# Three matmul passes over a 512-column block made as six over half a block

## The edit

`three_passes` makes the passes over the two halves of the block, one half after the other, each with its own weight load. When a triple both opens and closes its bank (all up triples), all three passes are split, and the first half is finished before the second begins. In a down triple the pass that opens the bank and the one that closes it stay whole, and the others are split. The wait for the low part of the up weights in block 0 now stands before the third half pass.

```diff
--- before.py
+++ after.py
@@ -577,11 +577,28 @@
         @block.tensor
         def _(pe):
             def three_passes(out, w_hi, w_lo, v_hi, v_lo, first=True, last=True, up_lo_pieces=0):
-                nc.tensor.matmul(out, w_hi, v_hi, start=first, stop=False)
-                nc.tensor.matmul(out, w_hi, v_lo, start=False, stop=False)
-                if up_lo_pieces:
-                    pe.wait_ge(up_lo_s, up_lo_pieces)
-                return nc.tensor.matmul(out, w_lo, v_hi, start=False, stop=last)
+
+                if first and last:
+                    for h in range(2):
+                        part = half(h)
+                        nc.tensor.matmul(out[:, part], w_hi, v_hi[:, part], start=True, stop=False)
+                        nc.tensor.matmul(out[:, part], w_hi, v_lo[:, part], start=False, stop=False)
+                        if up_lo_pieces and h == 0:
+                            pe.wait_ge(up_lo_s, up_lo_pieces)
+                        done = nc.tensor.matmul(out[:, part], w_lo, v_hi[:, part], start=False, stop=True)
+                    return done
+                if first:
+                    nc.tensor.matmul(out, w_hi, v_hi, start=True, stop=False)
+                for h in range(2):
+                    part = half(h)
+                    if not first:
+                        nc.tensor.matmul(out[:, part], w_hi, v_hi[:, part], start=False, stop=False)
+                    nc.tensor.matmul(out[:, part], w_hi, v_lo[:, part], start=False, stop=False)
+                    if not last:
+                        done = nc.tensor.matmul(out[:, part], w_lo, v_hi[:, part], start=False, stop=False)
+                if last:
+                    done = nc.tensor.matmul(out, w_lo, v_hi, start=False, stop=True)
+                return done
 
             def modulated(b):
                 nc.tensor.matmul(mod_ps[b], mod_w[:], xy[:, tok(b)], start=True, stop=True).then_inc(mod_mm, 1)
```

## The program it belongs to

```python
def modulate(x, y, weight):                       # x (64, 32, 128), y (64, 128)
    ys = y / sqrt(128)
    d = rsqrt(einsum('bi,io->bo', ys * ys, weight * weight) + 1e-8)
    return einsum('bsi,io->bso', x * ys[:, None, :], weight) * d[:, None, :]

def experts(x, t):                                # 2048 tokens of 128 features
    shared = sum(silu(x @ s_w1[e].T) * (x @ s_w3[e].T) @ s_w2[e].T for e in range(2)) / 2   # 256 wide
    s = sigmoid(concat([x, t]) @ W_router.T)      # 8 experts
    picked = top_k(s + router_bias, 2)
    gates = s[picked] / (sum(s[picked]) + 1e-9)
    routed = sum(gelu(x @ r_w1[e].T) @ r_w2[e].T * gates_full[:, e] for e in range(8))      # 128 wide
    return (shared + routed) / 4

x = x + modulate(x, cond, weight)
x = x + experts(x, cond)
```

## Where the time went without the edit

| what | value |
| --- | --- |
| time, median of three runs | 96.66 us |
| the profiled execution: its own time, its span | 96.4 us, 93.9 us |
| TensorE matmuls, busy | 89.4 us, 419 records |
| TensorE weight loads, busy | 73.0 us, 419 records, 188 ns for one of 128 x 128 |
| VectorE, ScalarE, GpSimd, busy | 72.3, 67.5, 43.7 us |
| VectorE from 30 to 40 us, busy | 9.58 of 10 us |
| chain that ended last | TensorE 93%, VectorE 3% |
| waits of TensorE that are listed | 1.2 us at the start for VectorE, 0.6 us for ScalarE |
| granted TensorE clock | 1.0 of full speed in every slice |

### Profiler output for the unedited kernel

One profiled execution on the slowest core, in us unless ns is written; L12 is line 12 of the kernel. 1 busy time (PEld: TensorE's weight loads), 2 busy tenths in 40 slices (PEclk: granted clock), 3 DMA queues, 4 the chain that ended last, 5 costly groups with the idle time before them and its releaser, 6 DMA issues.

```text
span 93.9 us, 1336 instructions
## 1 busy us (share of the span) xinstructions
PE 89.4 (95%) x419; PEld 73.0 (78%) x419; DVE 72.3 (77%) x129; ACT 67.5 (72%) x120; POOL 43.7 (47%) x47
## 2 busy tenths in 40 slices
PE   4997999999999999999999999999999999999980
PEld 4986666888788877888888888888888888888970
DVE  1377699999639999974699969699696996789740
ACT  2664679796798649749978887787787788779600
POOL 3136999925007999784131541505505235225500
PEclk9999999999999999999999999999999999999999
DMA  2979900000000000139996866667566665600203
GB/s 45 221 256 366 381 37 0 0 0 7 0 0 0 3 0 0 31 126 332 318 295 138 214 215 187 198 193 194 195 186 194 189 200 188 249 0 0 112 0 112
DMA packets 7397, 12.64 MB, mean 135 GB/s; under 512 B 960, under 2 KB 1984, under 8 KB 7392
## 3 DMA queue, kind: packets, MB, share of 16 engines
q1 hardware_dynamic: 6960, 12.24, 42.0%
q10 hardware_dynamic: 432, 0.33, 1.1%
HBM read 11.45 MB, written 1.11 MB: 134 GB/s over the span
## 4 chain that ended last, share of the span: by engine, by line
PE 93%; DVE 3%; issue 0%; DVEq 0%
PE up_ps L580 13%; PE up_ps L584 12%; PE up_ps L581 12%; PE acc_ps L584 10%; PE acc_ps L581 10%; PE acc_ps L580 10%; PE acc_ps L592 4%; PE misc_ps L584 3%; PE misc_ps L580 3%; PE misc_ps L581 3%; PE acc_ps L757 2%; PE acc_ps L761 2%; PE acc_ps L758 2%; PE misc_ps L587 2%; PE misc_ps L675 1%; PE misc_ps L676 1%
## 5 line engine op out<-in xcount | busy, mean ns | idle before, releaser
L511 POOL TENSOR_TENSOR hid_lo<-hidden,hid_hi 128x512 fp32r<-128x512 f32 x20 | 25.9, 1298 | 38.9 <-ACT hid_hi L271 38.9
L580 PE MATMUL up_ps<-x_hi,up_hi 128*128 128x512 f32 x50 | 21.1, 423 | 0.0
L584 PE MATMUL up_ps<-x_hi,up_lo 128*128 128x512 f32 x50 | 19.8, 397 | 0.0
L581 PE MATMUL up_ps<-x_lo,up_hi 128*128 128x512 f32 x50 | 19.6, 392 | 0.0
L271 ACT ACTIVATE hid_hi<-hidden 128x512 fp32r<-128x512 f32 x28 | 17.5, 624 | 2.5 <-DVE hidden L352 2.5
L584 PE MATMUL acc_ps<-hid_hi,down_lo 128*128 128x512 f32 x40 | 15.8, 394 | 0.0
L581 PE MATMUL acc_ps<-hid_lo,down_hi 128*128 128x512 f32 x40 | 15.7, 392 | 0.0
L580 PE MATMUL acc_ps<-hid_hi,down_hi 128*128 128x512 f32 x40 | 15.6, 390 | 0.0
L339 ACT ACTIVATE up_ps<-up_ps 128x512 f32<-128x512 f32 x20 | 11.6, 582 | 5.5 <-PE up_ps L584 5.5
L352 DVE TENSOR_TENSOR hidden<-activated,up_ps 128x512 f32<-128x512 f32 x16 | 10.9, 681 | 3.6 <-ACT activated L301 2.3
L301 ACT ACTIVATE activated<-up_ps 128x512 f32<-128x512 f32 x16 | 9.5, 593 | 5.5 <-PE up_ps L584 4.0
(11 more groups left out here) (112 smaller groups left out, 148.9 us busy)
## 6 DMA issues: line engine op xcount, KB each, us to landing
gate_wide<-gate_dram SPq DMA_DIRECT2D x32, 256.0 KB, 3.7
x<-x_blocks SPq DMA_DIRECT2D x3, 256.0 KB, 4.5
out_blocks<-xy SPq DMA_DIRECT2D x3, 256.0 KB, 3.4
up_w<-w_up_routed SPq DMA_DIRECT2D x1, 512.0 KB, 6.1
down_w<-w_down_routed SPq DMA_DIRECT2D x1, 512.0 KB, 6.8
x<-x_halves SPq DMA_DIRECT2D x2, 128.0 KB, 2.6
up_w<-w_up_shared SPq DMA_DIRECT2D x1, 256.0 KB, 4.6
down_w<-w_down_shared SPq DMA_DIRECT2D x1, 256.0 KB, 5.2
```

The costliest lines, as they stand in the source:

```text
L511: return nc.gpsimd.tensor_tensor(out, full, upper, ALU.subtract)
L580: nc.tensor.matmul(out, w_hi, v_hi, start=first, stop=False)
L581: nc.tensor.matmul(out, w_hi, v_lo, start=False, stop=False)
L584: return nc.tensor.matmul(out, w_lo, v_hi, start=False, stop=last)
```

## A guess before measuring

TensorE, busy 89.4 of 93.9 us, was taken as the bound. Gains of 0.65 + 0.5 = 1.15 us (late half pitch) or 0.3 us (early) were taken as 0.8 us, giving 95.9 us, range 95.2 to 97.0 us.

## On the chip

The edit cost 1.5% of the run time.

The kernel with split passes takes 97.72 us (median of four runs, 97.58 to 98.37), the kernel before 96.7 us in the same comparison. The ratio is 1.0146, with a 95% interval of 1.0113 to 1.0179: slower by 1.4 us, where 0.8 us less was forecast. The profiled execution has a span of 95.5 us (93.9 before).

The account below looks back on a forecast made before the run.

Parts of the forecast that it names:

- TensorE is the bound: Whole kernel: TensorE busy 89.4 of 93.9 us, and the chain that ended last is 93% TensorE.
- the distance between starts is the price of a pass: TensorE passes: what one costs is its start-to-start pitch, not its listed duration.
- the whole passes' 0.232 and 0.230 us: Pitch of 512-column passes before the change: 0.232 us in the shared stage, 0.230 us in the routed stage.
- The doubt about VectorE: From 30 to 40 us: some gain may be lost where VectorE is busy 9.6 of 10 us.
- the step that took a half pass to be 0.1134 us throughout: Split triples: last block's 0.1134 us pitch makes two halves cost 0.227 us, no dearer than one whole.
- a gain of 3 to 5 ns for each split pass: Late half pitch: 0.005 us per shared pass, 0.003 us per routed pass, 0.65 + 0.5 = 1.15 us.
- The early halves at 0.115 us: Six 256-column passes from 8.85 to 9.54 us, 0.115 us each, so two halves cost 0.230 us.
- the smaller of its two gains: Early half pitch: 0.002 us per shared split pass, nothing per routed one, 0.3 us in all.
- the slower outcome: Whole kernel: ends slower if the dense row of halves can't be held for 80 us; chance 0.13.
- its strongest rival: Split stages: short pitch not held over 80 us, 0.120 us a half, 2.6 us more, 99.3 us; slower's chance 0.13.
- the 9 ns of that sentence: Slower case, all 292 split passes: 0.240 us each, 0.009 us more per pass, 2.6 us in all.

## Afterwards

### Why the prediction was wrong

**Main cause.** TensorE sets the end, and in a long dense row two half passes cost more than one whole pass: 235.5 instead of 230.0 ns in the routed stages (162 passes), 233.7 instead of 231.7 ns in the shared ones (130 passes), and the 48 half passes of the last block, whose code didn't change, went from 113.3 to 117.8 ns. That is 0.90 + 0.25 + 0.21 = 1.36 us of the 1.41 us measured; read from start to start, the routed stage grew by 1.00 us, the shared one by 0.20 us and the last 41 passes by 0.18 us. With the routed stages alone split the kernel took 97.77 us against 96.54 (ratio 1.0131), with the shared ones alone 96.83 us (1.0027); the two add up to the loss of the whole change.

**Right: TensorE is the bound, and the distance between starts is the price of a pass.** The chain that ended last is TensorE to 93% before and 94% after, the other engines' busy times hardly moved, and the whole passes' 0.232 and 0.230 us were read rightly. No new wait came up: TensorE's waits are 1.6 us in all after, 1.8 us before, all of them before the first up triple was done. The doubt about VectorE, nearly full from 30 to 40 us, came to nothing.

**Wrong: the step that took a half pass to be 0.1134 us throughout.** The prediction took that number from the last block of the kernel before, 4.65 us long and behind 80 us of whole passes, and counted a gain of 3 to 5 ns for each split pass. In the changed kernel the halves stand 116.8 ns apart on average in the shared stage and 117.8 ns in the routed one. The size was off by 4%, which turned the sign: two times 113.4 is below 230, two times 117.8 above. The early halves at 0.115 us, from which it took the smaller of its two gains, were nearer to the truth, but still too short for both stages.

**Named, and undersized in its odds: the slower outcome.** The prediction did name as its strongest rival that the short distance can't be held in a long row of halves, with 0.120 us a half and 99.3 us, and gave "slower" a chance of 0.13 only. The direction was right; at 117.8 ns the price was 5.5 ns per split pass in the routed stage instead of the 9 ns of that sentence. A distance seen over 5 us in one place was no ground for so small a chance.

**What makes the halves slow.** Three things are shown. First, the distance depends on what ran before: with only the shared stages split, the last block, behind whole passes, ran at 113.4 ns a half; with only the routed ones split, the same code ran at 117.8 ns. It is not the number of matmuls alone, nor a state that lasts: in the shared stage of the changed kernel the six halves of a down triple took 0.71 us (118 ns each), and shortly behind them nine halves of up triples 1.02 us (113 ns each), with no whole pass in between:

```profile
25.98 0.28 PE L595 MATMUL acc_ps<-hid_hi,down_hi 128*128 128x256 f32 x1
...
26.69 0.28 PE L584 MATMUL up_ps<-x_hi,up_hi 128*128 128x256 f32 x1
...
27.03 0.28 PE L584 MATMUL up_ps<-x_hi,up_hi 128*128 128x256 f32 x1
...
28.05 0.28 PE L595 MATMUL acc_ps<-hid_hi,down_hi 128*128 128x256 f32 x1
```

Nor does the distance follow the DMA traffic: from 17.5 to 20.7 us and from 31 to 36 us the queues moved next to nothing (0 and 2 GB/s), and the halves stood 113 to 114 ns apart in most of the first stretch and 118 ns in the second.

Second, it isn't the order of weights and values: with the triples' passes reordered to that of the last block the kernel took 98.08 us against 96.54. Third, halves stand close to a floor set by the weight loads: with each pass cut into 384 and 128 columns the kernel took 113.3 us, and behind a first short pass the 128-column ones started 0.11 us apart, just as their loads did. The Trainium skill, in "TensorE: Matmul & The Clock Gate", section "LDWEIGHTS (loading the stationary operand)", gives a load as its columns divided by 1.2 in ns, from which 107 ns is an estimate for 128 columns; the trace's 0.11 us from load to load agrees. The same page of the Trainium skill, in its section "Back-to-back issue gap", gives the gap of an isolated matmul at the full clock as columns/2.4 + 2.5 ns, an estimate of 109 ns for a half and 216 ns for a whole pass, by which a whole pass would be cheaper than two halves by 2.5 ns. For a stream of pairs of load and matmul, as here, the section gives about 131 ns at 512 columns instead. The traces have the sign of the first but the sizes of neither, with 113 to 118 ns and 230 ns, and the measurement decides.

**What stays open.** Nearness to that floor explains at most a part. With one load in three cut to half its columns the split kernel lost 0.8% instead of 1.5%, while whole passes gained nothing from the same cut (ratio 0.9996). With that load cut to a quarter the ratio was 1.0140 (1.0087 to 1.0194), too wide to tell; but in the traces, from the start of the first triple to the start of the last pass, the split kernel took 82.38 us with full loads, 81.86 us with the half load and 81.88 us with the quarter, against 81.01 us before. So a shorter load gives back about 0.5 us of 1.4, and a still shorter one no more. Whether it is the load's length or less work in the array isn't shown either. Why a dense row of halves settles at 117.8 ns when the same passes can run at 113.3 ns, and what throws a row from one rhythm into the other, is not known.

### What to carry to other kernels

A cut of a matmul into two with the same weights need not be free on a TensorE-bound kernel, even where the second load hides and the trace shows short passes with next to no overhead: compare the distance between starts in a long row of them, in the stage where they will stand. A distance from a short stretch belongs to what ran before it; where the forecast's sign hangs on 4% of it, give both signs a real chance. Don't cut a pass so short that its successor's load of 128 columns, about 0.11 us here, no longer fits beside it: two halves cost 1.4 us in all, 384 and 128 columns 16.8 us.

### What the runs showed of the hardware that was not expected

- The same row of 256-column passes runs in one of two steady rhythms, 113.3 or 117.8 ns. In the shared stage of the changed kernel it went from one to the other and back several times; through the routed stage and the last block, 48 us, it kept the slow one. The whole passes of the kernel before lie between the doubles of the two: the three of an up triple in the routed stage take 230, 226 and 235 ns, over and over (twice 113.3 is 226.6, twice 117.8 is 235.6).
- The listed duration of a load, 188 ns, isn't what it occupies: loads follow each other every 0.11 us, and a pass can start 0.06 us after its own load did.
- With passes over 64 rows among passes over 128 rows, the three half passes of an up triple took 0.74 us at the full clock instead of 0.35 us. Only later did the granted clock go down from full speed to half (2.4 to 1.2 GHz), though TensorE was listed as busy without a break; it was 0.5 of full speed in nearly every slice from there on, and the three passes took 1.24 us. Here are the stretches in which it fell (stretch, its length, busy us of TensorE, its loads, VectorE, ScalarE and GpSimd, granted clock, DMA share, GB/s).

```profile
10.00:20.00 10.00, 10.00 (x37) 5.63 (x36) 6.15 (x9) 4.83 (x9) 7.53 (x10) 1.00 0.23 92
20.00:60.00 40.00, 40.00 (x123) 25.22 (x121) 14.41 (x33) 13.02 (x22) 7.61 (x6) 0.69 0.00 1
```
